# Adding depthwise tap products with GpSimd additions in place of accumulating DMAs

**Trace summary.** The page is one execution under the profiler, slowest core; times in us unless marked ns, Lnnn a source line. Parts: engine busy times, 40 slices in busy tenths (PEclk is TensorE's granted clock), DMA queues, the critical chain, the costliest instruction groups (busy, mean ns, idle before and its releaser), DMA issues.

```text
span 1016.2 us, 10185 instructions; the slowest of 8 cores (1003.7 to 1016.2 us)
## 1 busy us (share of the span) xinstructions
PE 668.1 (66%) x3796; PEld 573.0 (56%) x3796; DVE 779.6 (77%) x840; ACT 429.3 (42%) x735; POOL 88.7 (9%) x94
## 2 busy tenths in 40 slices
PE   0000000000202999999999979989989989999998
PEld 0000000000102999999898868869869779788445
DVE  3778877898778177887998858768878877887676
ACT  0000000000100456568677647658648658655242
POOL 0000000000000000011402201201200310200001
PEclk9999999999999999999999979989989999997898
DMA  8999999999995111368997977877887797773377
GB/s 256 338 340 339 339 339 339 338 339 338 334 330 181 59 40 67 56 105 154 179 160 168 211 182 179 180 200 183 180 222 187 156 246 193 140 194 84 83 216 214
DMA packets 56740, 212.96 MB, mean 210 GB/s; under 512 B 27300, under 2 KB 29300, under 8 KB 36212
## 3 DMA queue, kind: packets, MB, share of 16 engines
q1 hardware_dynamic: 37732, 157.46, 46.9%
q0 software_dynamic: 18960, 54.86, 29.7%
HBM read 155.68 MB, written 25.17 MB: 178 GB/s over the span
## 4 chain that ended last, share of the span: by engine, by line
DMA 43%; PE 37%; DVE 9%; ACT 4%; issue 4%; POOL 3%; SPq 1%; POOLq 0%; DVEq 0%; ACTq 0%
DMA t_buf<-in_x_all 25%; DMA acc<-tmp 18%; PE ps L568 6%; PE ps L633 5%; DVE y L988 5%; PE ps L596 4%; PE ps L597 4%; PE ps L598 4%; PE ps L683 3%; PE ps L668 2%; PE ps L664 2%; POOL pool_s L523 2%; ACT tmp L839 2%; DVE acc L1065 1%; PE ps L581 1%
## 5 line engine op out<-in xcount | busy, mean ns | idle before, releaser
L1065 DVE SCALAR_TENSOR_TENSOR acc<-t_buf,taps,acc 128x2048 f32<-128x2048 f32 (+4 forms) x218 | 373.0, 1721 | 29.4 <-DMA acc<-tmp 27.0
L568 PE MATMUL ps<-dft_s,xt 128*128 128x128 f32 x870 | 130.6, 289 | 252.8 <-DMA xt<-in_x_px 252.5
L988 DVE BATCH_NORM_STATS2 y<-t_buf 128x6 f32<-128x512 f32 x384 | 237.0, 682 | 58.9 <-DMA t_buf<-in_x_all 58.6
L568 PEld LDWEIGHTS ps<-dft_s,xt 128*128 128x128 f32 x870 | 120.4, 201 | 259.4 <-DMA xt<-in_x_px 253.6
L723 ACT ACTIVATE bx_hi<-ps 128x384 fp32r<-128x384 f32 x145 | 71.0, 490 | 281.8 <-PE ps L568 280.4
L596 PE MATMUL ps<-wi_hi,bx_hi 128*128 128x384 f32 x435 | 161.8, 372 | 5.7 <-DVE tf L1041 3.9
L597 PE MATMUL ps<-wi_lo,bx_hi 128*128 128x384 f32 x435 | 149.0, 343 | 0.0
L598 PE MATMUL ps<-wi_hi,bx_lo 128*128 128x384 f32 x435 | 148.7, 342 | 0.0
L1041 DVE TENSOR_TENSOR tf<-ps,fil 128x384 f32<-128x384 f32 x145 | 80.3, 554 | 55.9 <-PE ps L598 55.5
L633 PE MATMUL ps<-dftt_s,tf 128*128 128x128 f32 (+1 forms) x816 | 96.8, 274 | 0.7 <-DVE tf L1041 0.7
L633 PEld LDWEIGHTS ps<-dftt_s,tf 128*128 128x128 f32 x816 | 96.0, 192 | 1.1 <-DVE tf L1041 1.1
(11 more groups left out here) (74 smaller groups left out, 634.3 us busy)
## 6 DMA issues: line engine op xcount, KB each, us to landing
t_buf<-in_x_all SPq DMA_DIRECT2D x94, 1024.0 KB, 16.2
acc<-tmp POOLq DMA_DIRECT2D x30, 1024.0 KB, 8.9
xt<-in_x_px SPq DMA_DIRECT2D x25, 768.0 KB, 8.0
y<-in_x_own POOLq DMA_DIRECT2D x17, 1024.0 KB, 12.4
out<-y SPq DMA_DIRECT2D x17, 1024.0 KB, 7.6
xt<-in_x_px SPq DMA_DIRECT2D x9, 960.0 KB, 9.3
t_buf<-in_x_all SPq DMA_DIRECT2D x8, 256.0 KB, 15.4
out<-y SPq DMA_DIRECT2D x4, 512.0 KB, 5.0
```

The lines of the kernel that those rows point to most:

```text
L568: mm = nc.tensor.matmul(dft_bank(n)[:, k * P:(k + 1) * P], xt[:, g % XRING, q, k * P:(k + 1) * P], dft_s[:], start=(k == 0), stop=(k == KT ...
L988: ins = nc.vector.bn_stats(bnst[:, at:at + 6], ring[:, n % RING, i * BN:(i + 1) * BN])
L1065: nc.vector.scalar_tensor_tensor(dst, src, weight, dst, ALU.mult, ALU.add).then_inc(tap[k], 1)
```

**Starting point.**

| what | value |
| --- | --- |
| profiled execution, device time | 1017.98 us |
| span, slowest core (of 1003.7 to 1016.2 us) | 1016.2 us |
| TensorE (PE) busy | 668.1 us (66%) |
| VectorE (DVE) busy | 779.6 us (77%) |
| ScalarE (ACT) busy | 429.3 us (42%) |
| GpSimd (POOL) busy | 88.7 us (9%) |
| chain that ended last: share of DMA acc<-tmp | 18% |
| VectorE taps, all 218 | 373.0 us, mean 1721 ns |
| VectorE idle before a tap, ended by DMA acc<-tmp | 27.0 us |
| DMA acc<-tmp | 30 times, 1024.0 KB, 8.9 us from issue to landing (median) |
| GpSimd additions pool_s | 30 times, mean 1114 ns |

**Reference program.**

```python
def conv(x, fft_filter, w_in, w_dw, w_out):       # x: (2, 384, 256, 256) float32
    t = einsum('bchw,oc->bohw', x, w_in)
    t = irfft2(rfft2(8x8 patches of t) * fft_filter)
    t = conv_general_dilated(t, w_dw, (1, 1), 'SAME', feature_group_count=384)   # 3x3, depthwise
    x1, x2 = t[:, :192], t[:, 192:]
    return einsum('bchw,oc->bohw', gelu(x1) * x2, w_out)

out = x + conv(group_norm(x), ...)
```

**Modification.** ScalarE still makes the five products a window. GpSimd adds each onto acc with one tensor addition in SBUF, 128 x 2048 float32, instead of issuing a DMA. The one-element addition and its buffer are gone. The waits are the same ones, counted in ones where they were counted in sixteens. The order of the additions among GpSimd's DMA issues for the residual is the same. The name dma_taps becomes pool_taps.

```diff
             def add_tap(w, n):
 
-                if w >= NW or n >= len(dma_order(w)):
+                if w >= NW or n >= len(pool_order(w)):
                     return
-                k, i = dma_order(w)[n]
+                k, i = pool_order(w)[n]
                 if i:
 
-                    pool.wait_ge(tap_in[k], (dma_taps_before(k, w) + i) * 16)
+                    pool.wait_ge(tap_in[k], pool_taps_before(k, w) + i)
                 elif k:
 
                     pool.wait_ge(center_ready[k], centers_before(k, w + 1))
...
                 use = PRODUCTS.index((w, k, i))
-                pool.wait_ge(pool_step, use + 1)
                 pool.wait_ge(tmp_ready, use + 1)
-                nc.gpsimd.tensor_tensor(pool_s[:, 1:2], pool_s[:, 0:1], pool_s[:, 0:1], ALU.add).then_inc(pool_step, 1)
-                pool.dma_start(dw_ops(w, k)[1][i][0], tmp_rows(w, use), accum_op=ALU.add).then_inc(tap_in[k], 16)
+                dst = dw_ops(w, k)[1][i][0]
+                nc.gpsimd.tensor_tensor(dst, dst, tmp_rows(w, use), ALU.add).then_inc(tap_in[k], 1)
```

More of the change, by code:

```diff
@@ L177, with pool_taps, pool_taps_before, pool_order @@
 USE = _bank_uses()
-DMA_TAPS = (((0, 1), (0, -1)), ((0, 1), (0, -1)), ((0, 1),))
+POOL_TAPS = (((0, 1), (0, -1)), ((0, 1), (0, -1)), ((0, 1),))
 TMPS = 2
 TAPS_SLOT = (GROUPS_X - 3) % XRING
[L187 to L202, removed]
+def pool_taps(tile, w):
+    return POOL_TAPS[tile] if 2 <= w < NW - 3 else ()
+def pool_taps_before(tile, w):
+    return sum(len(pool_taps(tile, v)) for v in range(w))
+def pool_order(w):
+    return [(k, i) for k in (2, 1, 0) for i in range(len(pool_taps(k, w)))]
+PRODUCTS = [(w, k, i) for w in range(NW) for k, i in pool_order(w)]
 def vector_taps(tile, w):
@@ L208, in vector_taps @@
         return 0
-    return (8 if tile else 9) - len(dma_taps(tile, w))
+    return (8 if tile else 9) - len(pool_taps(tile, w))
 def centers_before(tile, w):
@@ L240, in conv_kernel @@
         g2 = sb("g2", [P, SR, SIDE], F32R)
-        pool_s = sb("pool_s", [P, 2])
         tf = sb("tf", [P, TFRING, CH])
@@ L299, in conv_kernel @@
         tap_in = [sem(f"tap_in{k}") for k in range(KT)]
-        pool_step = sem("pool_step")
         center_ready = [sem(f"center_ready{k}") for k in range(KT)]
@@ L329, in dw_ops @@
             dst = acc[:, k, r0:r0 + nr, c0:c0 + cols]
-            centers, by_dmas, others = [], [], []
+            centers, by_pool, others = [], [], []
             for di in (-1, 0, 1):
@@ L336, in dw_ops @@
                           taps[:, k, (di + 1) * 3 + dj + 1:(di + 1) * 3 + dj + 2])
-                    by_dma = (di, dj) in dma_taps(k, w)
-                    (centers if (di, dj) == (0, 0) else by_dmas if by_dma else others).append(op)
-            return centers, by_dmas, others
+                    on_pool = (di, dj) in pool_taps(k, w)
+                    (centers if (di, dj) == (0, 0) else by_pool if on_pool else others).append(op)
+            return centers, by_pool, others
         def tap_diag(tap):
@@ L493, in _ @@
             nc.gpsimd.memset(t_buf[:, 0, :, 1, 1:TW], 0.0).then_inc(zeroed, 1)
-            nc.gpsimd.memset(pool_s[:], 0.0).then_inc(pool_step, 1)
             def add_x(w, m):
@@ L520, in add_tap @@
                 use = PRODUCTS.index((w, k, i))
-                pool.wait_ge(pool_step, use + 1)
                 pool.wait_ge(tmp_ready, use + 1)
-                nc.gpsimd.tensor_tensor(pool_s[:, 1:2], pool_s[:, 0:1], pool_s[:, 0:1], ALU.add).then_inc(pool_step, 1)
-                pool.dma_start(dw_ops(w, k)[1][i][0], tmp_rows(w, use), accum_op=ALU.add).then_inc(tap_in[k], 16)
+                dst = dw_ops(w, k)[1][i][0]
+                nc.gpsimd.tensor_tensor(dst, dst, tmp_rows(w, use), ALU.add).then_inc(tap_in[k], 1)
             for S in range(NW + 1):
-                last = sum(len(t) for t in DMA_TAPS) - 1
+                last = sum(len(t) for t in POOL_TAPS) - 1
                 for n in range(last):
@@ L827, in product @@
             def product(w, n, h):
-                if n >= len(dma_order(w)):
+                if n >= len(pool_order(w)):
                     return
-                k, i = dma_order(w)[n]
+                k, i = pool_order(w)[n]
                 use = PRODUCTS.index((w, k, i))
@@ L835, in product @@
                     w_was, k_was, i_was = PRODUCTS[use - TMPS]
-                    act.wait_ge(tap_in[k_was], (dma_taps_before(k_was, w_was) + i_was + 1) * 16)
+                    act.wait_ge(tap_in[k_was], pool_taps_before(k_was, w_was) + i_was + 1)
                 _, src, weight = dw_ops(w, k)[1][i]
@@ L846, in gelu @@
                 if h == 0:
-                    if k == 0 and dma_taps(0, w):
-                        act.wait_ge(tap_in[0], dma_taps_before(0, w + 1) * 16)
+                    if k == 0 and pool_taps(0, w):
+                        act.wait_ge(tap_in[0], pool_taps_before(0, w + 1))
                     else:
@@ L900, in _ @@
                     c1 = [lambda n=n, w=w: evacuate_taps(w, n) for n in range(len(chunks(w)))]
-                m = [halves(product, w, n) for n in range(sum(len(t) for t in DMA_TAPS))] if w < NW else []
+                m = [halves(product, w, n) for n in range(sum(len(t) for t in POOL_TAPS))] if w < NW else []
                 g0, g2nd = halves(gelu, w, 0), halves(gelu, w, 2)
@@ L1057, in other @@
                     if n == 0:
-                        if dma_taps(k, w):
-                            dve.wait_ge(tap_in[k], dma_taps_before(k, w + 1) * 16)
+                        if pool_taps(k, w):
+                            dve.wait_ge(tap_in[k], pool_taps_before(k, w + 1))
                         else:
```

**Outcome.** New time over old: 1.0818, so slower.

The changed kernel takes 1101.12 us (median of 9 runs, 1099.15 to 1104.52), the kernel before 1018.79 us (8 runs beside them): ratio 1.0818, 95% interval 1.0796 to 1.0839. It is 8% slower, and beyond the forecast range. Some executions of any kernel here fall into a slower state of the chip, and the ratios leave them out.

The account below looks back on a forecast made before the run. The prediction took VectorE, held by GpSimd's additions, to bound the six full windows: 61.7 + 21.5 us, plus about 3, less 1.5, gives 84.7 us against 79.4. Six windows add 32 us: 1050 us, range 1015 to 1085.

Parts of the forecast that it names:

- The two engines exclude each other: In the six full windows, GpSimd's additions and VectorE's two-SBUF-input instructions cannot run together; VectorE waits as long when GpSimd came first.
- An addition costs 4.3 us: Each 128x2048 GpSimd addition, estimated from memsets at 0.7 ns an element over three passes; five a window take 21.5 us.
- VectorE loses 20 us a window: In each full window, five additions hold VectorE 21.5 us, less 1.5 us that falls where VectorE idles anyway.
- A window is VectorE's busy time plus about 3 us of waits for ScalarE: Each full window becomes VectorE's 83.2 us plus about 3 us, less 1.5 us: 84.7 us, 5.3 us over 79.4.
- TensorE has 73.9 us of work a window: TensorE, fullest engine before the change, is busy 73.9 us of a 79.4 us full window, leaving about 5.5 us to win.
- The base of the sum: The full window of 79.4 us before the change, from which the forecast counted 5.3 us more for each of six windows.
- The strongest way to the other side: Additions cost near 2.3 us or fall into VectorE's 17.7 us idle a window; TensorE loses half its idle; near 1003 us.
- At most 33 us to win by removing the DMAs: Removing thirty accumulating DMAs from the six full windows gains at most TensorE's idle time, about 5.5 us a window.

**Why the prediction was wrong.**

The direction was right and the size was not: 1050 us forecast, range 1015 to 1085, measured 1101.12 us. The main cause is shown: GpSimd's additions read SBUF, and while one runs VectorE's taps, which have two SBUF inputs, are held. The 114 large taps went from 2346 to 3383 ns, 118 us in all. With the additions cut to one element the kernel took 974.4 us (the kernel before, beside it, 1013.3 us) and the taps 2344 ns; with three GpSimd memsets in place of each addition, equally long but without reads, it took 976.65 us and they took 2345 ns.

- **The two engines exclude each other, read off one-element additions that lasted 2.25 us behind a tap and 0.20 us alone.** Right. The hold works both ways: a tap that comes second took 6.15 us, an addition that comes second 6.14 us.
- **An addition costs 4.3 us, from memset rows: 0.7 ns an element, three passes.** Near the mark. The shortest took 4.58 us, and one that had to wait for a tap took 4.45 us from the tap's end. The Trainium skill, "GPSIMD Engine Reference", section "3.1 Elementwise — side-by-side cycle accounting", gives 4497 ns as measured for an addition of this size; the trace agrees (4.45 us). That the estimate came so near was in part luck: a 128x2048 memset took 1.81 us here, 0.88 ns an element, and three of them 5.4 us.
- **VectorE loses 20 us a window (21.5 less 1.5).** Right: 118.2 / 6 = 19.7 us.
- **A window is VectorE's busy time plus about 3 us of waits for ScalarE, 84.7 us.** This is the step that failed. VectorE's waits were 10.1 us (60.6 us of idle time in six windows), and a window took 91.5 us on the mean. 42.4 us of the 60.6 are waits for TensorE's mixes, of which the forecast had none; the waits for ScalarE were 17.2 us, 2.9 a window, as forecast, though by luck: in the kernel before they were 43.4 us, 7.2 a window. There VectorE had already waited 21.4 us for the mixes, 3.6 us a window, and the sum had no term for it. The forecast made VectorE the bound and let TensorE, with 73.9 us of work a window, hide behind it. But they pass work to each other each few microseconds. A tap held for 4 us delays the multiplication by the filter (tf) behind it, which empties a PSUM bank of TensorE's mixes, and TensorE stops: 64.1 us in all, where it was 2.4 us before the change. That what VectorE then needs comes late for this reason fits the waits, but is argued. With each addition cut into two halves, the same sum held VectorE 112.4 us, nearly as long, but it waited only 9.8 us for mixes, its idle time was 3.0 us a window, and the kernel took 1051.78 us, 1.0369 times the kernel before on the same chip. Its window of 83.3 us is what the forecast's sum describes; whole additions cost 4.5 points of ratio more (1.0818 less 1.0369).
- **TensorE has 73.9 us of work a window.** It isn't a constant. For the same 2601 matmuls it was busy 424.4 us at a mean granted clock of 1.00 without pauses, 437.5 us at 0.96 in the kernel before, 443.6 us at 0.96 with halves, and 468.0 us at 0.91 in the changed kernel. A pause was paid twice, as idle time and as slower matmuls after it: behind one of 3.32 us the granted clock went from 1.00 to 0.50, and a matmul followed the last after 0.32 us instead of 0.17. The sum of the pauses does not set the clock by itself: with halves they were 56.4 us and in the kernel before 25.2 us, at 0.96 both. That it is the fallen clock that makes VectorE wait for the mixes fits these rows, but no run held the clock and kept the pauses: it is argued, not shown.
- **The base of the sum.** The six windows were rated by one of 79.4 us; their mean is 77.1 us. Of the 9.1 us a window that the forecast missed (14.4 measured, 5.3 forecast), 2.3 us are this and 6.8 us the waits (7.1 us more of them, 0.3 us less busy time).
- **The strongest way to the other side, additions near 2.3 us or in idle time, ending near 1003 us.** With additions over half of the rows, which took 2.4 us at the shortest, the kernel took 1005.5 us, so the time was right for that case. The way to it was another: the taps still slowed to 2799 ns, of VectorE's 51.7 us more only 17.5 us fell into its idle time, and the other 34.2 us were made up for by the 38.0 us that the DMAs' going gave. The reserve was also less than it seemed: of VectorE's idle time before, 15.4 us a window on the mean, 4.5 us were waits for these DMAs.
- **At most 33 us to win by removing the DMAs.** Too low: the kernel with one-element additions, which shows what the DMAs' going gives alone, is 4.0 points faster than before, about 39 us; in the six windows 38.0 us (462.7 less 424.8). Of these, 13.1 us are TensorE's own, from the clock (437.5 less 424.4).

The account is thus, in the six windows: 38.0 us gained by the DMAs' going, 124.4 us lost to the additions' reads of SBUF, 86.4 us lost in all. Of the 124.4 us, the run with halves keeps 75.2 us (499.9 less 424.8), while 49.2 us come only with additions in one piece. Of these 49.2 us, TensorE's slower matmuls are 24.4 us and its longer pauses 24.8 us; why additions in one piece bring them was not settled. Giving TensorE a third bank for mixes, taken from its inverse transforms and outputs, made the changed kernel 1109.09 us, while the same banks cost the kernel before 26 us (1040.62 us against 1014.59 us): the gap shrank from 8.2 to 6.8 points, but two things changed at once.

**What to carry to other kernels.**

In this kernel GpSimd was not a free engine for tensor additions beside a busy VectorE: before work is moved to it, add its full time to VectorE's wherever VectorE's instructions have two SBUF inputs, and look in the trace for a tiny GpSimd instruction that lasts as long as the VectorE instruction beside it. Where such work must go there, cut it in pieces, since one long hold stopped TensorE behind VectorE here (4.5 points of ratio between one piece and two); and do not take the loaded engine's busy time plus today's waits for the new time of a stage when two engines hand work to each other within it. TensorE's busy time in a stage with pauses is no lower bound and no constant: rate it at the clock that it had.

**What the runs showed that was not expected.**

- GpSimd instructions that only write did not hold VectorE: 90 memsets of 128x2048 (168 us of GpSimd) left the taps at 2345 ns.
- Splitting each of 30 additions in two took the kernel from a ratio of 1.0818 to 1.0369, though VectorE was held nearly as long and GpSimd was busy longer (261.9 us against 193.9 us).
- With one-element additions TensorE idled 0.4 us in 424.8 us (25.2 us of 462.7 us before), and it also did the same matmuls 13.1 us quicker than in the kernel before, at a mean clock of 1.00 instead of 0.96.
- Accumulating DMAs that stood for 18% of the chain were worth about 39 us of 1013.3 us when they were taken away with nothing in their place.
